# Two of the sixteen states of a state-space loop weighted on VectorE, and small weights of two mixture-of-experts layers loaded earlier

### What does this kernel compute?

```python
def step(h, inp):                       # scanned over 1024 positions
    x_t, dt_t, B_t, C_t = inp
    dA  = jnp.exp(dt_t[:, :, None] * A[None])
    dBx = dt_t[:, :, None] * B_t[:, None, :] * x_t[:, :, None]
    h = h * dA + dBx                    # [batch, 512 channels, 16 states]
    y = jnp.einsum('bdn,bn->bd', h, C_t)
    return (h, y)
y = ys.transpose(1, 0, 2) + x_act * D
...
logits = xf @ router_w.T                # MoE: top 2 of 8 experts
top_v, top_i = jax.lax.top_k(logits, K)
probs = jax.nn.softmax(top_v.astype(jnp.float32), axis=-1)
...
out = h + moe(rmsnorm(h, norm2_w), gate_w, w1, w3, w2)   # second layer
```

### What does the change do?

States 5 and 11 of each block are neither transposed nor multiplied with a diagonal matrix: behind the scan VectorE multiplies `h` with row C (the same for all partitions), and TensorE adds the result to `y` with two products of the identity, 512 columns each. Their slots in `dg` hold that row instead of a diagonal. Both router matrices are loaded in the first stage, `norm2_w` at the start of the second attention. Six of the sixteen tiles of the second MoE's normalised rows are scaled during that attention. In both MoE layers GpSimd takes the weights of the two experts and one half of a one-hot product from VectorE.

```diff
+SUMMED_DIRECTLY = (5, 11)
+def state_sums(count):
+    order, owed = [], None
+    for at in range(count):
+        if at % NS in SUMMED_DIRECTLY:
+            order.append(("direct", at))
+            continue
+        order.append(("turn", at))
+        if owed is not None:
+            order.append(("sum", owed))
+        owed = at
+    return order + [("sum", owed)]
...
             def load_diag(b, q):
...
+                odd = 2 * q + 1 in SUMMED_DIRECTLY
...
+                if odd:
+                    sp.dma_start(dg[:, 2 * q + 1, :], d_c[b, 2 * q + 1:2 * q + 2, :].to_broadcast([P, L])).then_inc(s_dgin[q], 16)
...
                 dve.tensor_tensor_scan(h[:, at % 2, :], pair(at % 2), dbx[:, at % 2, :], 0.0, ALU.mult, ALU.add).then_inc(s_h, 1)
+                if n in SUMMED_DIRECTLY:
+                    if kk % CD == 0:
+                        dve.wait_ge(s_dgin[n // 2], dg_landed(n // 2, kk // CD))
+                    dve.wait_ge(s_h, at + 1)
+                    dve.tensor_tensor(h[:, at % 2, :], h[:, at % 2, :], dg[:, n, :], ALU.mult).then_inc(s_weighted, 1)
...
+            def add_state(at):
+                pe.wait_ge(s_weighted, sum(1 for a in range(at + 1) if a % NS in SUMMED_DIRECTLY))
+                for half in range(2):
+                    mm = pe.matmul(ps[:, 6 + half, :], ident[:, :], h[:, at % 2, half * 512:(half + 1) * 512],
+                                   start=False, stop=False, skip_group_check=True)
+                mm.then_inc(s_y, 1)
...
             sp.dma_start(cst[:, :], g.d["moec"]).then_inc(s_in, 16)
-            sp.dma_start(rw[:, :, :], router.rearrange("(k p) e -> p k e", p=P)).then_inc(s_in, 16)
-            if norm_w is not None:
-                sp.dma_start(nwb[:, :], norm_w.rearrange("(a n) -> a n", a=1).to_broadcast([P, D])).then_inc(s_in, 16)
...
                 norm = Norm(dve, own, g, hs)
+                dve.sem_inc(s_nrm, 1)
                 norm.spread(1, True)
-                dve.wait_ge(s_in, 16 * NIN)
-                for j in range(NT):
+                for j in range(SCALED_AHEAD, NT):        # SCALED_AHEAD = 6
...
-            own(dve.reciprocal(prob[:, 0, :], den[:, :]))
-            own(dve.tensor_tensor(prob[:, 1, :], prob[:, 0, :], ex[:, :], ALU.mult))
-            for k in range(2):
-                own.mark(dve.tensor_tensor(wsum[:, k, :, :], hot[:, k, :, :], over(prob[:, k, :], EXP), ALU.mult))
-            own.wait()
-            if hs is None:
-                dve.wait_ge(s_xn, 1)
-            dve.tensor_tensor(xn[:, :, D:W], byj(wsum[:, 0, :, :]), byj(wsum[:, 1, :, :]), ALU.add).then_inc(s_wt, 1)
+            dve.reciprocal(prob[:, 0, :], den[:, :]).then_inc(s_prob, 1)     # the rest on GpSimd
...
-            for k in range(2):
-                own.mark(dve.tensor_tensor(v[:, 1, k * NT:(k + 1) * NT, :], oht[:, k * NT:(k + 1) * NT, :], spread(jcol, S), ALU.mult))
-            own.wait()
+            own(dve.tensor_tensor(v[:, 1, 0:NT, :], oht[:, 0:NT, :], spread(jcol, S), ALU.mult))     # the other half on GpSimd
```

More of the change, by code:

```diff
@@ L197, in _ @@
             sp.dma_start(front.win, w_in.rearrange("(k p) n -> p k n", p=P)).then_inc(front.s_win, 16)
-            sp.wait_ge(s_io[1], 16)
+            for layer in range(2):
+                sp.dma_start(g.rw[layer][:, :, :], g.d[f"router{layer}"].rearrange("(k p) e -> p k e", p=P)).then_inc(s_io[1], 16)
+            sp.wait_ge(s_io[1], 16 * 3)
         @block.scalar
@@ L260, in mamba @@
         NIT = BK * NS
+        diagonals = [n for n in list(range(2, NS)) + [0, 1] if n not in SUMMED_DIRECTLY]
+        ND = len(diagonals)
+        ring = [sum(1 for j in range(ND) if j % 4 == r) for r in range(4)]
+        sums = state_sums(NIT)
+        summed = {at: i + 1 for i, (what, at) in enumerate(s for s in sums if s[0] != "turn")}
+        turned_at = [at for what, at in sums if what == "turn"]
+        turn_of = {at: i for i, at in enumerate(turned_at)}
         bb, dg, ud, xz, h, dbx, hts = front.bb, front.dg, front.ud, front.xz, front.h, front.dbx, front.hts
@@ L300, in mamba @@
         s_da, s_dbx, s_h, s_tp, s_ht, s_y = sem("da"), sem("dbx"), sem("h"), sem("tp"), sem("ht"), sem("y")
+        s_weighted = sem("weighted")
         s_skip, s_gated, s_gin, s_op, s_res = sem("skip"), sem("gated"), sem("gin"), sem("op"), sem("res")
@@ L311, in ud_landed, with dg_landed @@
             return 32 * (kk // 2)
+        def dg_landed(q, b):
+            return 16 * (b + (q > 0)) * (2 if 2 * q + 1 in SUMMED_DIRECTLY else 1)
         @block.sync
@@ L330, in spill_rows @@
                 sp.wait_ge(s_xd, b + 1)
-                if b == 1:
-                    sp.dma_start(d_c, xd[b][32:48, :]).then_inc(s_cout, 16)
+                sp.dma_start(d_c[b], xd[b][32:48, :]).then_inc(s_cout, 16)
                 sp.dma_start(d_b[b], xd[b][64:80, :]).then_inc(s_bout, 16)
@@ L336, in spill_diag @@
                 sp.wait_ge(s_dg, j + 1)
-                sp.dma_start(d_dg[(j + 2) % NS], stage[j % 4] if j < NS - 2 else dg[:, j + 2 - NS, :]).then_inc(s_dgfull[j % 4], 16)
+                n = diagonals[j]
+                sp.dma_start(d_dg[n], stage[j % 4] if n > 1 else dg[:, n, :]).then_inc(s_dgfull[j % 4], 16)
             def place_words(q):
@@ L342, in place_words @@
                     sp.dma_start(flat_dg[:, q * P:q * P + (P - 1) * (L + 1) + 1:L + 1],
-                                 d_c[:, q * P:(q + 1) * P]).then_inc(s_dgout, 16)
+                                 d_c[1, :, q * P:(q + 1) * P]).then_inc(s_dgout, 16)
             def load_ud(kk):
@@ L372, in load_diag @@
                     sp.wait_ge(s_y, (b * CD - 1) * NS + 2 * q + 2)
-                sp.dma_start(dg[:, 2 * q:2 * q + 2, :], d_dg[2 * q:2 * q + 2].rearrange("n p l -> p n l")).then_inc(s_dgin[q], 16)
+                odd = 2 * q + 1 in SUMMED_DIRECTLY
+                sp.dma_start(dg[:, 2 * q:2 * q + 2 - odd, :],
+                             d_dg[2 * q:2 * q + 2 - odd].rearrange("n p l -> p n l")).then_inc(s_dgin[q], 16)
+                if odd:
+                    with nc.allow_non_contiguous_dma(reason="one row for all partitions"):
+                        sp.dma_start(dg[:, 2 * q + 1, :], d_c[b, 2 * q + 1:2 * q + 2, :].to_broadcast([P, L])).then_inc(s_dgin[q], 16)
             def spill_dt(b, k):
@@ L389, in _ @@
             spill_xa(1, 1)
-            for j in range(NS):
+            for j in range(ND):
                 spill_diag(j)
@@ L396, in _ @@
             sp.wait_ge(s_bout, 16 * B)
+            sp.wait_ge(s_cout, 16 * B)
             sp.wait_ge(s_low, BK)
@@ L410, in _ @@
             sp.wait_ge(s_ip, BK + CD)
-            for landed in s_dgfull:
-                sp.wait_ge(landed, 16 * NS // 4)
+            for landed, uses in zip(s_dgfull, ring):
+                sp.wait_ge(landed, 16 * uses)
             load_diag(0, 1)
@@ L461, in _ @@
                     if kk == 1:
-                        sp.wait_ge(s_cout, 16)
                         for q in range(1, NS // 2):
-                            sp.wait_ge(s_dgin[q], 16)
+                            sp.wait_ge(s_dgin[q], dg_landed(q, 0))
                     for q in range((kk - 1) * TB // 2, kk * TB // 2):
@@ L549, in _ @@
                 dve.wait_ge(s_dbx, at + 1)
-                if at >= 2:
-                    dve.wait_ge(s_tp, 2 * (at - 1))
+                if at >= 2 and at - 2 in turn_of:
+                    dve.wait_ge(s_tp, 2 * (turn_of[at - 2] + 1))
+                elif at >= 2:
+                    dve.wait_ge(s_y, summed[at - 2])
                 dve.tensor_tensor_scan(h[:, at % 2, :], pair(at % 2), dbx[:, at % 2, :], 0.0, ALU.mult, ALU.add).then_inc(s_h, 1)
+                if n in SUMMED_DIRECTLY:
[3 more added lines that the diff above has]
+                    dve.tensor_tensor(h[:, at % 2, :], h[:, at % 2, :], dg[:, n, :], ALU.mult).then_inc(s_weighted, 1)
                 if n == 1 and kk > 0:
@@ L557, in _ @@
             dve.tensor_tensor(xz[:, 0, :], xz[:, 0, :], xz[:, 1, :], ALU.mult).then_inc(s_gated, 1)
-            dve.wait_ge(s_tp, 2 * NIT)
+            dve.wait_ge(s_tp, 2 * len(turned_at))
             norm = Norm(dve, own, g, x)
@@ L611, in gate @@
                 if i == 0:
-                    for landed in s_dgfull:
-                        act.wait_ge(landed, 16 * NS // 4)
+                    for landed, uses in zip(s_dgfull, ring):
+                        act.wait_ge(landed, 16 * uses)
                 if i == CD:
@@ L669, in _ @@
             for at in range(NIT):
[L670 to L674, removed]
+                for half in range(2 if at in turn_of else 0):
+                    i = turn_of[at]
+                    act.wait_ge(s_tp, 2 * i + half + 1)
+                    if i >= 2:
+                        act.wait_ge(s_y, summed[turned_at[i - 2]])
+                    act.activation(hts[:, i % 2, half * 512:(half + 1) * 512], ps[:, 4 + half, :], ACT.Copy).then_inc(s_ht, 1)
                 if at + 2 < NIT:
@@ L683, in _ @@
```

(110 more changed lines are left out.)

2 lines of the change are left out of this document (1 added, 1 removed).

### What does the profiler show before the change?

The page is one execution under the profiler, slowest core; times in us unless marked ns, Lnnn a source line. Parts: engine busy times, 40 slices in busy tenths (PEclk is TensorE's granted clock), DMA queues, the critical chain, the costliest instruction groups (busy, mean ns, idle before and its releaser), DMA issues. The chain is left out here.

```text
span 2405.5 us, 36418 instructions
## 1 busy us (share of the span) xinstructions
PE 2248.0 (93%) x12746; PEld 1822.1 (76%) x12746; DVE 1631.8 (68%) x3035; ACT 1305.8 (54%) x2356; POOL 1125.1 (47%) x662
## 2 busy tenths in 40 slices
PE   7989999985999979999997989999999999958997
PEld 3379999984888868998886667777777777736776
DVE  6678888868888865446665865466456545558996
ACT  4476777724665545344434554646456464535664
POOL 0458999911333323343354455454545545303443
PEclk9899999997999999999999999999999999988999
DMA  4593361219522221000001000000000001046332
GB/s 143 219 375 85 119 277 71 84 61 298 149 35 35 36 64 37 1 1 1 1 1 55 25 1 20 25 1 21 1 25 1 20 9 36 1 130 200 50 50 39
DMA packets 109655, 168.46 MB, mean 70 GB/s; under 512 B 31266, under 2 KB 78498, under 8 KB 107428
## 3 DMA queue, kind: packets, MB, share of 16 engines
q1 hardware_dynamic: 94500, 145.35, 17.4%
q0 software_dynamic: 14976, 20.78, 5.3%
HBM read 118.57 MB, written 47.60 MB: 69 GB/s over the span
## 5 line engine op out<-in xcount | busy, mean ns | idle before, releaser
L704 POOL TENSOR_TENSOR mb_dbx<-mb_ud,mb_bb 128x1024 f32<-128x1024 f32 x128 | 301.9, 2363 | 75.9 <-DVE mb_h L552 36.8
L552 DVE TENSOR_TENSOR_SCAN mb_h<-ps,mb_dbx 128x1024 f32<-128x1024 f32 x128 | 292.2, 2288 | 57.7 <-ACT ps L665 47.5
L2261 DVE CUSTOM_DVE_ANT_0 ps<-ps,a_mask 128x1024 f32<-128x1024 f32 (+7 forms) x256 | 194.5, 761 | 166.6 <-PE ps L2481 165.8
L2382 ACT ACTIVATE a_eT<-ps 128x512 f32<-128x512 f32 x288 | 171.3, 595 | 241.8 <-PE ps L2492 239.9
L2502 PE MATMUL ps<-a_eT,a_v 128*128 128x512 f32 x576 | 296.5, 596 | 4.9 <-ACT a_eT L2382 4.9
L2337 POOL TENSOR_TENSOR a_e<-a_e,a_rc 128x1024 f32<-128x1024 f32 (+5 forms) x144 | 188.8, 1319 | 229.7 <-DVE a_rc L2250 229.2
L847 PE MATMUL ps<-mb_dg,mb_hts 128*128 128x128 f32 x2048 | 252.6, 277 | 4.2 <-DMA mb_dg<-mb_ddiag 3.8
L847 PEld LDWEIGHTS ps<-mb_dg,mb_hts 128*128 128x128 f32 x2048 | 241.3, 194 | 5.9 <-DMA mb_dg<-mb_ddiag 4.1
L1992 POOL TENSOR_TENSOR a_elo<-a_e,a_ehi 128x1024 fp32r<-128x1024 f32 x48 | 117.6, 2450 | 207.0 <-PE ps L1776 106.9
L2366 ACT ACTIVATE a_e<-ps,a_nb 128x1024 f32<-128x1024 f32 (+5 forms) x192 | 156.1, 813 | 66.9 <-DVE a_nb L2261 61.7
L1239 PE MATMUL ps<-e_wd,e_work 128*128 (+1 forms) x780 | 189.3, 385 | 1.9 <-ACT e_work L1139 1.9
(11 more groups left out here) (410 smaller groups left out, 5884.9 us busy)
## 6 DMA issues: line engine op xcount, KB each, us to landing
mb_bb<-mb_db_rows SPq DMA_DIRECT2D x16, 1024.0 KB, 10.0
mb_dg<-mb_ddiag SPq DMA_DIRECT2D x15, 1024.0 KB, 12.2
e_wg<-in_g SPq DMA_DIRECT2D x8, 688.0 KB, 9.9
e_wu<-in_u SPq DMA_DIRECT2D x8, 688.0 KB, 10.9
e_wd<-in_d SPq DMA_DIRECT2D x8, 640.0 KB, 10.0
mb_ddiag<-mb_dbx SPq DMA_DIRECT2D x8, 512.0 KB, 3.7
mb_xz<-mb_dxa SPq DMA_DIRECT2D x8, 512.0 KB, 3.5
e_rows<-raw SPq DMA_DIRECT2D x2, 2048.0 KB, 8.6
```

The source lines that it names most:

```text
L552: dve.tensor_tensor_scan(h[:, at % 2, :], pair(at % 2), dbx[:, at % 2, :], 0.0, ALU.mult, ALU.add).then_inc(s_h, 1)
L704: pool.tensor_tensor(dbx[:, at % 2, :], ud[:, kk % 2, 0, :], bb[:, n, :], ALU.mult).then_inc(s_dbx, 1)
L2261: dve.tensor_tensor_reduce(row_of(n, w), row_of(n, w), cut(mask[:, L - w:L], w), -SCALE, 3e38, ALU.add, ALU.min, nb[:, q:q + 1]).then_inc( ...
L2382: act.activation(eT[:, k % ER, :], ps[:, bank[what, u, i, h], :], ACT.Copy).then_inc(s["eT"], 1)
```

### How fast was the old version?

| what | before |
|---|---|
| time, median of 3 runs (lowest to highest) | 2410.33 us (2409.57 to 2412.18) |
| profiled execution: its own time, its span | 2407.32 us, 2405.5 us |
| busy: PE, PEld, DVE, ACT, POOL | 2248.0, 1822.1, 1631.8, 1305.8, 1125.1 us |
| first and last scan of the state-space loop start at | 140.2 and 494.2 us |
| in the loop: scan on DVE (L552), `dbx` on POOL (L704), mean | 2288 ns, 2363 ns |
| in the loop: decay on ACT (L665), one copy to `hts` (L674), mean | 1122 ns, 595 ns |
| granted TensorE clock, 200 to 450 us | 1.00 of full speed |
| one product of two 128x1024 f32 SBUF tiles on DVE (L557) | 1224 ns |
| four router matmul instructions of 512 columns, f32 (L1169) | 1.88 us |
| first MoE layer, on DVE: L1322, L1324 x2, L1328 | 0.17, 0.49, 0.37 us |

### What was predicted before the run?

The loop was taken as bound by both gapless TensorE and the ring through VectorE's scans, at 2.66 us a turn. About 12 us lost there against about 11.6 us gained elsewhere meant no change: 2411 us, range 2402 to 2420.

### Faster or slower?

New time over old: 1.0049, so close to no change.

| what | before | after |
|---|---|---|
| time, median (lowest to highest) | 2410.33 us (2409.57 to 2412.29, 5 runs) | 2422.10 us (2421.71 to 2423.61, 5 runs) |
| ratio, 95% interval | | 1.0049 (1.0034 to 1.0063) |
| profiled execution: span | 2405.5 us | 2420.1 us |
| first scan to last scan of the loop start at | 140.2 to 494.2 us | 141.0 to 511.6 us |
| busy: PE, DVE, POOL | 2248.0, 1631.8, 1125.1 us | 2243.4, 1660.6, 1138.8 us |

The kernel is slower by 0.49%, or 11.8 us.

A forecast was written before the change was run, and what follows sets the result against it.

The forecast's parts named there:

- 12 us lost in the loop: Loop: sixteen direct states at 0.9 us each, the two of the first block probably hidden; about 12 us lost.
- 11.6 us gained elsewhere: Outside the loop: about 8 us at the second MoE layer plus 3.6 us of VectorE work in both MoE layers.
- Two limits lie on each other in the loop: Loop turn of 2.66 us: TensorE issues without a gap, and the scan-to-decay chain leaves VectorE only 0.37 us idle.
- ring: Loop: scan, transposes, copies and decay of two turns later, closing with only 0.37 us of idle VectorE between two scans.
- A product of 1.22 us between two scans delays the next by about 0.9 us: VectorE in the loop: the product can use 0.37 us of idle time; the next scan starts some 0.9 us late.
- The skip term: Loop block: 1.41 us more on VectorE made it 43.89 us instead of 42.56, so 1.33 us were not made up.
- The product takes 1.22 us: VectorE in the loop: each direct state adds a product of 1.22 us between two scans.
- the strongest way to a slower kernel: Loop: the product runs at say 2.3 us beside GpSimd's, adding 14 x 1.1 us and giving about 2426 us.
- The two direct states of the first block vanish in a wait for a DMA: First block of the loop: its two direct states probably cost nothing, hidden in a DMA wait later in that block.
- The second MoE layer starts 8 us earlier: Second MoE layer: the norm's weights wait (5.83 us) and first four scalings (1.68 us) leave the chain, about 8 us gained.
- 1.8 us in each MoE layer from handing work to GpSimd: Each MoE layer: VectorE loses about 1.0 us of expert weights and half of 1.54 us; 3.6 us in both.
- The router load ahead gives nothing in the first layer: First MoE layer: loading the router early gains nothing, since VectorE is busy without a gap there.

### Why the prediction missed

The kernel took 2422.1 us, where 2411 with a range of 2402 to 2420 was forecast. The main cause of the slowdown is VectorE's product with row C, placed between two scans. With all states transposed again and the rest of the change kept, the kernel took 2406.6 us, 0.13% less than before the change; with the products it took 0.49% more. Their price has two parts. With the wait for row C moved ahead of the scan, so that no product is slow, the ratio was 1.0024: so the slow products cost 1.0049 - 1.0024 = 0.25%, 6 us, and the rest of what states 5 and 11 (the direct states) cost is 1.0024 - 0.9987 = 0.37%, 9 us.

The forecast set 12 us lost in the loop against 11.6 us gained elsewhere. About 15 us were lost and about 3 gained. So some 3 of the 11 us by which it missed lie in the price of the products, and some 8 to 9 in the gains. Two steps failed: that every product takes 1.22 us, and that moving work into the second attention and to GpSimd brings its full length and costs nothing where it goes. The time left the stated range only by both together: with no slow product 2415.3 us was measured, and with 8.6 us more of gain the time would have been about 2413.5 us (an estimate from the forecast gain less the measured one).

- *Two limits lie on each other in the loop, so TensorE's relief is lost.* Right. With the product left out and TensorE's relief kept, a block of 16 turns took 43.58 us against 43.89 before the change. Taking two states' transposes, copies and diagonal products away is worth 0.3 us in a block as long as scan, transposes, copies and decay form a ring.
- *A product of 1.22 us between two scans delays the next by about 0.9 us.* Right in kind, too high in size: a block without slow products grew from 43.9 to 45.1 us, 1.2 us for two products, 0.6 each. The product alone costs (45.10 - 43.58) / 2 = 0.76 us, and TensorE's relief gives 0.15 us of it back, which the forecast had put at nothing. The skip term, which was taken to show the same, brings no such relief. TensorE's four wide instructions took 1.98 us, where about 1.7 was assumed.
- *The product takes 1.22 us.* This step failed. Twelve of the sixteen took 1.22 us, but four took 3.40 us, because GpSimd's own product had started 0.02 to 0.03 us earlier and VectorE's stood until it was done. In the fifth block TensorE then idled for 3.1 us, its granted clock fell to a mean of 0.57 over the next 4 us, and the scan two states on waited another 1.55 us for it. That block took 52.04 us instead of 45.1. The other two slow products stand in the first block and cost nothing that shows: with them the skip term behind it came at 197.00 us, and without them at 197.47. That the product runs slower beside GpSimd's was named as the strongest way to a slower kernel, but as 2.3 us for every product. In these runs it was 1.22 or 3.40 us and nothing between, by the order of two starts. Moving the wait for row C ahead of the scan took the slow ones away (all sixteen between 1.224 and 1.226 us, 2415.3 us); putting the wait into all blocks made all sixteen 3.40 us and the kernel 2457.2 us. The Trainium skill, "SBUF — State Buffer", section "Who interferes with whom", states that a VectorE instruction with two SBUF inputs contends with a GpSimd instruction that reads SBUF, over a shared pair of ports that is an exclusive lock, and that the order of issue decides which one blocks. These runs agree: VectorE's product took 3.40 against 1.22 us where GpSimd was first, and three GpSimd products took 8.20 us against 7.08 where VectorE was. The scan, which takes one of its inputs from PSUM, ran at 2.29 us beside GpSimd throughout; by the same section a VectorE instruction with at most one SBUF input, outside the two-port modes, does not contend.
- *The two direct states of the first block vanish in a wait for a DMA.* Borne out: with all states transposed the skip term behind the first block came at 196.96 us, with direct states at 197.00, slow products and all. VectorE's two long waits at the end of that block shrank from 4.0 us each to 0.2 and 0.4. The block still ended 1.9 us later than before the change, in both kernels; the row of B that it waits for landed 1.1 us later, for a reason that was not tested.
- *The second MoE layer starts 8 us earlier.* It was 7.0 us, from the last addition of the attention to the start of the ranking. But the forecast put no price on the six scalings that moved into the second attention, and its last unit got 3.3 us longer. They too read two SBUF inputs beside GpSimd's products: a pair took 2.07 us beside a GpSimd product of 1.62 us, 1.22 beside one of 0.77 us, and 0.79 in the MoE layer. With all states transposed the loss was the same (3.3 us), so it doesn't come from the loop. That the contention alone makes the 3.3 us was not tested on its own.
- *1.8 us in each MoE layer from handing work to GpSimd.* This step failed too, and it is the largest part of the missing gain: 3.6 us were forecast for the two layers and about nothing came. From the start of the stage to the finished list of `ids` the first layer lost 0.5 us (38.07 before, 38.57 after); from ranking to list the second gained 0.4. The half of the one-hot product left on VectorE took 1.86 us where both halves had taken 1.54, since GpSimd's half started 0.03 us ahead. And in the second layer ScalarE next waits for the store of `x` to the output, which landed 11.6 us after its issue. It had landed 1.0 us behind the list before, now 2.2 us, and held the chain 0.9 us longer.
- *The router load ahead gives nothing in the first layer.* Right that it gives nothing: the first transposes ran 2 us earlier relative to the stage, TensorE then idled 2.6 us, and the first four router products took 3.56 us instead of 1.88. How much of the layer's 0.5 us comes from that was not tested.

On the scale of the profiled executions the sum is: 0.8 us ahead of the loop, 16.6 in it (8.2 of them in the fifth block), 3.3 in the second attention's last unit, 0.5 in the first MoE layer, 0.9 in the store and about 1 in the last expert loop; against them 7.4 gained at the second MoE layer and about 1 between the first layer's list and the second attention. That makes 14.6 us. The last two amounts of about 1 us are differences between two traces and have no cause shown.

### What carries over to other kernels?

Before work is given to VectorE, or from VectorE to GpSimd, look at what the other one does at that moment: here a product of two SBUF tiles on VectorE and a product on GpSimd ran one behind the other, and splitting an operation between the two gained nothing (1.86 us for a half, 1.54 for the whole before). Where they must meet, try to let the one that others wait for start first (here VectorE's, 1.22 us instead of 3.40), and keep even waits that are already met out of the gap ahead of it. In a ring of engines relief for one of them may be worth little (here 0.3 us a block), while work put between two scans was paid for (1.5 us a block).

### What did the runs show of the hardware?

- A product of two 128x1024 f32 tiles took 1.22 us on VectorE when it started 0.05 us ahead of GpSimd's product, and 3.40 us when it started 0.02 us behind it. Nothing between was seen: with the wait for row C ahead of the scan all sixteen were short, with a wait behind the scan in every block all sixteen were long. GpSimd's product took 2.34 us where it started first and 3.38 us where it started second.
- A semaphore wait that had long been met, put between scan and product on VectorE, was enough to turn that order, and cost the whole kernel 35 us over six blocks (one run).
- A small scan of 7 columns with both inputs in SBUF took 0.51 us beside a GpSimd operation of 0.61 us that had started 0.13 us earlier (0.17 before the change, with GpSimd idle), so short instructions seem to be held as well.
- TensorE, at 2.4 GHz, idled for 3.1 us behind the slow product, and four instructions of 512 columns then took 3.56 us instead of 1.98. In other places with the same gap (3.12 us) they took 1.98 us. With all sixteen products slow, eight of sixteen such gaps were followed by the longer time and eight by the shorter, so the fall of the clock does not follow every such gap; what decides it stays open.
